# A two-layer graph network: when the square roots of layer two are taken, and which engine scales its last rows

### What does this kernel compute?

```python
edge_index = jnp.stack([src, dst])
h = jnp.maximum(_layernorm(x, axis=-1), 0.0)
x = x + _L0_gnn_ref(h, edge_index, ...)   # layer one: two 128x128 products, mean over links
h = jnp.maximum(_layernorm(x, axis=-1), 0.0)
x = x + _L1_gnn_ref(h, edge_index)        # layer two:
#   deg  = segment_sum(ones, dst);  norm = deg**-0.5 [src] * deg**-0.5 [dst]
#   out  = relu(segment_sum(h[src] * norm, dst))
```

### Which lines change?

Six things, all in layer two. The roots of the next blocks are issued after three rows of a step, not six. The first four blocks have scales of their own, where only the first two had them. GpSimd scales the last gathered row of each fourth block (3, 7, ..., 91: 23 blocks), and the last two rows of the last six blocks (92 to 97). GpSimd's step issues its gathers first, and then does its row. The last block is stored in two halves, even rows and odd rows. A step of VectorE at the start takes fewer statistics, since some are taken ahead of the loop.

```diff
-MID1 = 6
+MID1 = 3
+SINGLES = 4
+LAST_BLOCKS = 6
+POOL_EVERY = 4
-        return 1 if first(place(1, turn, off)[0], 2) else 2 * (off % 2 == 0)
+        return 1 if first(place(1, turn, off)[0], SINGLES) else 2 * (off % 2 == 0)
-    def by_pool(off):
-        return False
+    def by_pool(turn, off):
+        if isinstance(turn, int) and turn * RING[1] + off >= NB - LAST_BLOCKS:
+            return 2 * (turn * RING[1] + off < NB)
+        return int(off % POOL_EVERY == POOL_EVERY - 1)
...
             def store(l, turn, off):
+                if l == 1 and isinstance(turn, int) and i == NB - 1:
+                    for g in range(2):
+                        sp.wait_ge(*((s_even, 1), (y_ready, NB))[g])
+                        sp.dma_start(out[i * (BT * P):NB * (BT * P), :].rearrange("(p j) d -> p j d", p=P)[:, g:BT:2, :],
+                                     made(1, off % HR[1])[:, g:BT:2, :]).then_inc(stored[1][off % HR[1]], 16)
+                    return
...
-            def last_row1(turn, off):
+            def last_rows1(turn, off):
                 i, s, _ = place(1, turn, off)
-                r = ROWS - 1
+                n = by_pool(turn, off)
                 pool.wait_ge(norm_ready[1], lots(turn, off))
                 pool.sem_inc(idx_seen[1], 1)
                 if not first(i, HR[1]):
                     pool.wait_ge(agg_ready, i - HR[1] + 1)
                     pool.sem_inc(idx_seen[1], 1)
-                h = H[1][:, off % HR[1], DRAWS - 1, :]
-                nc.gpsimd.tensor_scalar(h, row(1, s, r), scale[:, s, r:r + 1], shift[:, s, r:r + 1],
-                                        ALU.mult, ALU.add).then_inc(row_scaled, 1)
+                h = H[1][:, off % HR[1], DRAWS - n:DRAWS, :]
+                for r in range(ROWS - n, ROWS):
+                    nc.gpsimd.tensor_scalar(H[1][:, off % HR[1], r - BT, :], row(1, s, r), scale[:, s, r:r + 1],
+                                            shift[:, s, r:r + 1], ALU.mult, ALU.add).then_inc(row_scaled, 1)
                 pool.wait_ge(row_scaled, pool_rows(turn, off))
                 pool.sem_inc(idx_seen[1], 1)
                 nc.gpsimd.tensor_scalar(h, h, 0.0, None, ALU.max).then_inc(row_ready, 1)
...
-                if l == 1 and there(l, turn, off + 1) and by_pool(off + 1):
-                    last_row1(turn, off + 1)
                 gathers(l, turn, off + GATHER_AHEAD)
+                if l == 1 and there(l, turn, off + 1) and by_pool(turn, off + 1):
+                    last_rows1(turn, off + 1)
...
-                    normalise(1, turn, off + 1, range(MID1, ROWS - by_pool(off + 1)))
+                    normalise(1, turn, off + 1, range(MID1, ROWS - by_pool(turn, off + 1)))
...
-                    if by_pool(off):
-                        pe.wait_ge(row_ready, pool_rows(turn, off))
+                    if by_pool(turn, off):
+                        pe.wait_ge(row_ready, pool_blocks(turn, off))
...
                 stats(1, 0, 2, GOT)
+                stats(1, 0, 3, OWN)
+                params(2)
...
+                starting = first(turn, 1) and off == 0
                 if there(1, turn, off + 3):
-                    stats(1, turn, off + 3)
-                n = together(turn, off + 2)
+                    stats(1, turn, off + 3, GOT if starting else range(0, ROWS, 2))
+                n = 0 if starting else together(turn, off + 2)
```

More of the change, by code:

```diff
@@ L133, in together, with pool_blocks @@
             return 0
-        return 1 if first(place(1, turn, off)[0], 2) else 2 * (off % 2 == 0)
-    def by_pool(off):
-        return False
+        return 1 if first(place(1, turn, off)[0], SINGLES) else 2 * (off % 2 == 0)
[3 more added lines that the diff above has]
+        return int(off % POOL_EVERY == POOL_EVERY - 1)
     def own_rows(i):
         return len(range(FIRST_ROWS, i + 1))
+    def pool_blocks(turn, off):
+        if isinstance(turn, int) and turn * RING[1] + off >= NB - LAST_BLOCKS:
+            return own_rows(NB - 1) + (NB - LAST_BLOCKS) // POOL_EVERY + turn * RING[1] + off - (NB - LAST_BLOCKS) + 1
+        return own_rows(NB - 1) + turn * (RING[1] // POOL_EVERY) + (off + 1) // POOL_EVERY
     def pool_rows(turn, off):
-        return own_rows(NB - 1) + turn * (RING[1] // 2) + (off + 1) // 2
+        last = turn * RING[1] + off + 1 - (NB - LAST_BLOCKS) if isinstance(turn, int) else 0
+        return pool_blocks(turn, off) + max(last, 0)
     def lots(turn, off):
-        return 1 if first(place(1, turn, off)[0], 1) else turn * (RING[1] // 2) + off // 2 + 2
+        return off + 1 if first(place(1, turn, off)[0], SINGLES) else turn * (RING[1] // 2) + (off + SINGLES) // 2 + 1
     def schedule(l, eng, step):
@@ L440, in gnn @@
         s_open = sem("banks_opened")
+        s_even = sem("last_even_rows_ready")
         used = dict(idx=(0, 1, 3), got=(0, 2, 3, 4), old=(0, 1, 3), var=(0, 2, 3), sd=(0, 2, 3), msg=(0, 1, 2, 3),
@@ L481, in step @@
                     sp.wait_ge(dis_ready, old + 1)
-                else:
+                elif not isinstance(turn, int) or old < NB - 1:
                     sp.wait_ge(y_ready, place(l, turn, old)[0] + 1)
@@ L521, in _ @@
             for s in range(HR[1]):
-                sp.wait_ge(stored[1][s], 16 * len(range(s, NB, HR[1])))
+                sp.wait_ge(stored[1][s], 16 * (len(range(s, NB, HR[1])) + (s == (NB - 1) % HR[1])))
             def general():
@@ L600, in may_gather @@
                     pool.sem_inc(idx_seen[l], 1)
-                    if l == 1 and by_pool(off):
-                        pool.wait_ge(row_ready, pool_rows(turn, off) - RING[1] // 2)
+                    if l == 1 and by_pool(turn, off - RING[1]):
+                        pool.wait_ge(row_ready, pool_blocks(turn, off - RING[1]))
                         pool.sem_inc(idx_seen[1], 1)
@@ L764, in normalise @@
                                                 bias=shift[:, s, r:r + 1], scale=scale[:, s, r:r + 1])
-                    if r == BT - 1 or r == rows[-1] and r > BT:
+                    if r == BT - 1 or r == rows[-1] and r >= BT:
                         last.then_inc(h_ready[l], 1)
@@ L1326, in stats @@
                     dve.wait_ge(x_loaded[s], uses * 16)
-                in_twos = l == 1 and not first(i, 2)
+                in_twos = l == 1 and not first(i, SINGLES)
                 for r in rows:
@@ L1433, in finish1 @@
                     last.then_inc(y_ready, 1)
+                elif isinstance(turn, int) and i == NB - 1:
+                    last.then_inc(s_even, 1)
             def step0(turn, off):
@@ L1525, in step1 @@
                     inverses1(turn, off + 2, n)
-                if there(1, turn, off + 1) and not (first(turn, 1) and off == 0):
+                if there(1, turn, off + 1) and not starting:
                     select(1, turn, off + 1)
```

### What does the profiler show before the change?

One profiled execution on the slowest core, in us unless ns is written; L12 is line 12 of the kernel. 1 busy time (PEld: TensorE's weight loads), 2 busy tenths in 40 slices (PEclk: granted clock), 3 DMA queues, 4 the chain that ended last, 5 costly groups with the idle time before them and its releaser, 6 DMA issues.

```text
span 1147.3 us, 31287 instructions
## 1 busy us (share of the span) xinstructions
PE 856.4 (75%) x10292; PEld 771.2 (67%) x10292; DVE 1025.0 (89%) x2875; ACT 1051.0 (92%) x2728; POOL 708.9 (62%) x836
## 2 busy tenths in 40 slices
PE   1589999999999999999999993444444454544444
PEld 1478999989999999999899993444444343444433
DVE  7899999999999999999988867898998899899985
ACT  1689999999999999999898984999999999999996
POOL 3756667767767766767555315777666666666650
PEclk6599999999999999999999997555555555555555
DMA  4446666766666666666555563799999999999993
GB/s 126 163 130 190 190 194 199 209 191 202 200 193 206 203 196 195 206 194 205 179 178 178 170 236 115 206 307 300 287 284 294 298 280 297 281 297 284 296 291 152
DMA packets 76794, 252.44 MB, mean 220 GB/s; under 512 B 16114, under 2 KB 16484, under 8 KB 76676
## 3 DMA queue, kind: packets, MB, share of 16 engines
q1 hardware_dynamic: 57412, 210.46, 55.6%
q0 software_dynamic: 19264, 40.48, 14.4%
HBM read 146.50 MB, written 104.37 MB: 219 GB/s over the span
## 4 chain that ended last, share of the span: by engine, by line
PE 48%; ACT 36%; DVE 9%; issue 4%; POOL 1%; DMA 1%; ACTq 0%; DVEq 0%; POOLq 0%; SPq 0%
PE p_O L920 15%; PE p_O L934 13%; ACT p_T L763 13%; ACT p_O L763 12%; ACT work L763 9%; PE p_T L900 8%; PE p_T L881 6%; PE p_O L930 3%; DVE ST L1338 3%; DVE area L1410 1%; PE p_T L856 1%; PE p_T L906 1%; ACT sd L741 1%; POOL X L659 1%; PE p_O L976 1%
## 5 line engine op out<-in xcount | busy, mean ns | idle before, releaser
L763 ACT ACTIVATE work<-X,shift,scale 128x128 f32<-128x128 f32 x1280 | 522.9, 486 | 1.9 <-DVE shift L1385 1.6
L1338 DVE BATCH_NORM_STATS2 ST<-X 128x6 f32<-128x256 f32 x1080 | 374.7, 414 | 10.4 <-DMA X<-x_table,IDX 8.4
L659 POOL DMA_INDIRECT X<-x_table,IDX x294 | 279.6, 951 | 122.5 <-issue 75.6
L659 POOL DMA_INDIRECT X<-in_x,IDX x294 | 289.3, 984 | 101.2 <-issue 70.6
L976 PE MATMUL p_O<-work 32*128 32x128 f32 x1600 | 156.1, 435 | 112.9 <-ACT work L763 112.9
L976 PE MATMUL p_T<-work 32*128 32x128 f32 x1536 | 149.8, 435 | 110.0 <-ACT work L763 110.0
L920 PE MATMUL p_O<-wnT,area 128*128 128x128 f32 x1568 | 217.6, 282 | 7.2 <-DVE area L1410 7.1
L976 PEld LDWEIGHTS p_O<-work 32*128 32x128 f32 x1600 | 135.2, 322 | 127.3 <-issue 102.8
L976 PEld LDWEIGHTS p_T<-work 32*128 32x128 f32 x1536 | 129.8, 322 | 123.0 <-issue 102.2
L934 PEld LDWEIGHTS p_O<-wsT,area 128*128 128x128 f32 x1568 | 206.6, 192 | 7.5
L934 PE MATMUL p_O<-wsT,area 128*128 128x128 f32 x1568 | 207.2, 275 | 0.0
(11 more groups left out here) (162 smaller groups left out, 901.2 us busy)
## 6 DMA issues: line engine op xcount, KB each, us to landing
x_table<-area SPq DMA_DIRECT2D x98, 528.0 KB
X<-x_table SPq DMA_DIRECT2D x98, 528.0 KB, 5.8
X<-in_x SPq DMA_DIRECT2D x98, 512.0 KB, 4.3
out_x<-area SPq DMA_DIRECT2D x98, 512.0 KB
X<-in_x,IDX POOLq DMA_INDIRECT x294, 2.8
X<-x_table,IDX POOLq DMA_INDIRECT x294
es<-in_src SPq DMA_DIRECT2D x1, 488.5 KB, 4.7
ed<-in_dst SPq DMA_DIRECT2D x1, 488.5 KB, 5.4
```

Source lines behind the costliest of these rows:

```text
L659: nc.gpsimd.indirect_dma_start(got(s)[:, k, 0:w], None, table, bass.IndirectOffsetOnAxis(ap=IDX[:, s, k:k + 1], axis=0)).then_inc(gathered ...
L763: last = nc.scalar.activation(o, row(l, s, r), ACT.Relu, bias=shift[:, s, r:r + 1], scale=scale[:, s, r:r + 1])
L1338: last = V.bn_stats(ST[:, s, r:r + 2, :].rearrange("p r k -> p (r k)"), of)
```

### How fast was the old version?

| | before |
|---|---|
| median of 3 runs | 1147.85 us (1147.55 to 1151.46) |
| profiled execution: its own time / its span | 1149.22 us / 1147.3 us |
| busy over the span: PE, DVE, ACT, POOL | 75%, 89%, 92%, 62% |
| layer two, 900 to 1000 us: busy DVE, ACT, POOL | 90.04, 99.96, 65.47 us |
| the same stretch: DMA share, rate | 0.92, 288 GB/s |
| granted clock of TensorE: layer one, layer two | 0.97, 0.50 |

### What did the forecast say?

The bound of layer two was to move from ScalarE to GpSimd: last gather at about 1122 us, six pairs of rows to 1136 us, plus 10.8 us of tail less 0.5 us, is 1146 us; range 1134 to 1155 us.

### Faster or slower?

The kernel now needs 0.94% less time.

The changed kernel takes 1138.51 us (median of 8 runs, 1137.08 to 1139.84), the kernel before 1149.15 us in the same comparison: a ratio of 0.9906, 95% interval 0.9895 to 0.9917, 10.6 us faster. The profiled execution took 1140.54 us, its span 1138.7 us, 8.6 us less than the span before. It was slower than all eight timed runs, so the traces account for some 2 us less than the times.

A forecast was written before the change was run, and what follows sets the result against it.

The forecast's parts named there:

- the case that was priced for the lower end: Layer two: GpSimd's rows slip into gaps, up to 14 us that ScalarE loses come through, about 1134 us; no chance given.
- The step that ScalarE bounds layer two, at 0.386 us a row, 13.5 us for 35 rows: Layer two: ScalarE works back to back at 0.386 us a row; taking 35 rows from it takes away 13.5 us.
- The step that GpSimd becomes the bound, its last gather ending at 1122 us instead of 1110.3 us: Layer two: 23 rows take GpSimd 43 us, 11 to 14 us more than it has, so gathers end about 1122 us.
- A row costs GpSimd 1.6 us and not 1.9 us: GpSimd in layer two: a row takes 0.764 + 0.566 us, with the gaps between an estimated 1.9 us.
- the 31.8 us at which it waited ahead of the staging: GpSimd in layer two: its wait at the staging of indices, 31.8 us, is all it has to spare.
- The six pairs, 13 to 16 us behind the last gather: End of layer two: six pairs of GpSimd rows at 2.2 to 2.6 us each, 13 to 16 us, to 1136 us.
- Earlier roots remove VectorE's waits and count nothing, VectorE not being the limit: Layer two: earlier roots remove VectorE's waits of 39.9 us, but VectorE is not the limit, so nothing is counted.
- Single scales save one or two us at the start: Start of layer two: single scales for blocks 2 and 3 should save ScalarE one or two us.
- The split store saves half a us: Tail behind ScalarE's last row: its 10.8 us stay, less about half a us for the split store.

### Why was the prediction right or wrong?

The forecast was 1146 us with a range of 1134 to 1155 us and "within 0.5%" as the likeliest of three outcomes; measured were 1138.5 us, 0.9% faster. The range held, but not for the reason that the forecast gives for its middle: that rests on GpSimd becoming the limit of layer two, which did not happen. What came is near the case that was priced for the lower end, that GpSimd's rows find room and ScalarE's saving comes through.

**The main cause.** ScalarE, busy 100 us of 100, was relieved of 35 rows at 0.386 us each (one in each fourth block and a pair in each of the last six), and stayed the engine that sets the pace. With the changed kernel's GpSimd rows taken out, the kernel took 1145.85 us against 1150.33 us before, so about 4 us of the 10.6 us are due to the rest of the change and about 7 us to the rows. Between blocks 16 and 88 the traces give the price of a row: 312.3 us with no GpSimd rows, 308.9 us with nine (a row in each eighth block), 305.4 us with eighteen (a row in each fourth block, and no pairs at the end), 0.385 us a row; the changed kernel itself took 306.4 us, with 0.7 us of waits in it.

**The step that ScalarE bounds layer two, at 0.386 us a row, 13.5 us for 35 rows:** right. Not all of the 13.5 us arrived. From block 0 to ScalarE's last row layer two took 430.5 us without GpSimd rows, and less 13.5 us that would be 417.0 us; it took 422.7 us. The 5.7 us between them are in the main ScalarE's new waits for VectorE's finish, 5.6 us in six pieces, which come from GpSimd's late rows: with a row in each eighth block, or with the six pairs alone, there are none. Its waits for statistics became 0.8 us shorter, and 0.9 us more went in pieces too small for any list of waits.

**The step that GpSimd becomes the bound, its last gather ending at 1122 us instead of 1110.3 us:** wrong, and the step that mis-sized the result. The last gather ended at 1109.6 us. Two terms were off. A row costs GpSimd 1.6 us and not 1.9 us: between the end of a gather and the start of the next lie 1.9 us with a row and 0.30 us without, and these 0.30 us were already counted in the 1.25 us of a gather with its gap. Timeline of the changed kernel, GpSimd at a staging of indices and at one row:

```profile
1061.63 0.95 POOL L679 DMA_INDIRECT X<-x_table,IDX  x1 [0.30 <-issue]
1062.58 0.21 POOL L613 COPY IDX<-SRC 128x12 int32 x1
1062.95 0.98 POOL L679 DMA_INDIRECT X<-x_table,IDX  x1 [0.16 <-POOL IDX L613]
...
1086.38 0.95 POOL L679 DMA_INDIRECT X<-x_table,IDX  x1 [0.30 <-issue]
1087.37 0.71 POOL L640 TENSOR_SCALAR work<-X,scale,shift 128x128 f32<-128x128 f32 x1
1088.28 0.54 POOL L644 TENSOR_SCALAR work<-work 128x128 f32<-128x128 f32 x1 [0.20 <-POOL work L640]
1089.21 1.04 POOL L679 DMA_INDIRECT X<-x_table,IDX  x1 [0.40 <-ACT p_O L783]
```

Secondly, GpSimd had more to spare than the 31.8 us at which it waited ahead of the staging. Behind it another 14.4 us were idle before (0.76 us at a typical staging); they shrink to 3.9 us (0.16 us) when GpSimd is not made to wait first. That is 31.8 + 10.5 = 42.3 us of room. The 23 rows took 36 us of it (42.8 us between their gathers, less 23 x 0.30), and longer gathers (971 ns on the mean, not 951) took 294 x 0.020 = 5.9 us: all the room, and nothing beyond. So GpSimd was at its limit at one row in four blocks, with its gathers done no later than before, where the forecast had it 11 to 14 us over. But ScalarE had become faster, and GpSimd could not follow: its last gather ended 26.2 us ahead of ScalarE's last row before, 22.8 us ahead with the six pairs alone, 21.7 us ahead with a row in each eighth block and the pairs, and 17.8 us ahead in the changed kernel.

**The limit itself was real.** With a row in each second block the kernel took 1182.9 us, 33 us slower than before. With a row in each eighth block it took 1139.3 us, as good as with each fourth: the other half of these rows brings nothing that can be measured.

**The six pairs, 13 to 16 us behind the last gather:** right in size (1109.7 to 1124.0 us, 14.3 us), wrong in what follows, since the gathers ended early: the pairs ended 3.5 us ahead of ScalarE's last row. ScalarE's last stretch, behind block 88, became 4.2 us shorter with the pairs alone, and 0.8 us shorter when they were added to the row in each fourth block. There GpSimd's last gather ended 7 us after ScalarE had begun the first of these six blocks (1109.6 and 1102.7 us), and the pairs queue behind it; with the pairs alone it ended 1.1 us ahead of that (1106.3 and 1107.4 us).

**Earlier roots remove VectorE's waits and count nothing, VectorE not being the limit:** wrong in both halves. With the early roots alone VectorE still waited 37.4 us of 39.9 us; the waits went only with a row in each fourth block (6.6 us without the pairs, 5.0 us with them), where VectorE waits for TensorE's sums instead (30.3 us in the changed kernel). But the roots set the moment at which VectorE goes on to its finish, and the finish frees the PSUM banks that ScalarE waits for. The early roots alone took the kernel from 1150.33 to 1147.37 us.

**Single scales save one or two us at the start:** too much. Together with the new order of VectorE's first steps they shortened the first sixteen blocks by 0.8 us, while the early roots lengthened them by 2.3 us; the start as a whole became 1.2 us longer. ScalarE's 2.5 us wait for the statistics of blocks 2 and 3 went, and waits of 0.6, 1.7, 1.2 and 2.2 us came. The last of them comes from GpSimd, which does its gathers first. No run took the single scales, VectorE's new first steps or the new order of GpSimd's step by itself. Timeline of the changed kernel, GpSimd's row of block 3 and what follows from it:

```profile
730.72 0.45 POOL L640 TENSOR_SCALAR work<-X,scale,shift 128x128 f32<-128x128 f32 x1
...
731.96 2.09 PE L996 MATMUL p_T<-work 32*128 32x128 f32 x32 [10.99 <-POOL work L644]
...
734.24 0.69 DVE L1450 SCALAR_TENSOR_TENSOR area<-p_T,X 128x512 f32<-128x512 f32 x1 [3.04 <-PE p_T L996]
...
736.69 0.46 ACT L783 ACTIVATE p_T<-X,shift,scale 128x128 f32<-128x128 f32 x1 [2.15 <-DVE area L1450]
```

**The split store saves half a us:** the wrong sign. From ScalarE's last row to the end it was 10.8 us in both kernels without the split and 11.3 to 11.4 us in all six with it. Up to VectorE's last finish nothing changed (5.68 us before, 5.71 us after); from there to the end it was 5.1 us without the split and 5.6 to 5.7 us with it. The second half can only be issued behind the first, whose issue ends 0.11 us after that finish, and the two issues of the changed kernel are dear: the line of the split store (duration in ns, least, median, most), where the whole store of a block mostly took 350 ns to issue.

```profile
L488 SPq DMA_DIRECT2D out_x<-area x2: 632/654/675, 1132.6 to 1133.3; - x2
```

The later start (0.16 us behind the finish, where it was 0.03 us) and the longer issue (0.63 us, where it was 0.34 us) are 0.4 of the 0.5 us. This is read from the traces; no run took the split out of the changed kernel by itself.

### What carries over to other kernels?

Before moving work to an engine that paces transfers, count its room in its own order of work: waits ahead of an instruction and the idle behind it both shrink when the engine falls behind, and the room used up is paid where its results are awaited, several engines on. Try half the dose: a row in each eighth block did as well as one in each fourth. And a slack engine's wait is free only if nobody waits for what it does next: its length matters less than the moment at which it ends, so look at what starts right behind the engine's next instructions, not only at the list of waits.

### What did the runs show of the hardware that was not expected?

GpSimd's scaling of a row takes 0.45 us in some places and 0.71 us in others. Timeline of the changed kernel, VectorE and GpSimd:

```profile
1070.12 0.68 DVE L1391 TENSOR_TENSOR work<-iota,DL 128x512 f32<-128x512 f32 x1
1070.41 0.71 POOL L640 TENSOR_SCALAR work<-X,scale,shift 128x128 f32<-128x128 f32 x1
```

In 17 of the 23 fourth blocks it takes 0.69 to 0.72 us. In all of these it starts inside VectorE's comparison of two SBUF operands, and ends 0.40 us after VectorE goes on to its next instruction (here at 1070.72 us). In the other six, 0.45 or 0.46 us, VectorE is at statistics or at a finish when it starts. The Trainium skill, page "SBUF — State Buffer", section "Who interferes with whom", has it that a VectorE instruction with two SBUF inputs contends with a GpSimd instruction that reads SBUF, and that the order of issue decides which of the two is held up; this trace agrees (0.71 against 0.45 us, with VectorE first).

The granted clock of TensorE was 0.50 in the whole of layer two before, which is its lower level of 1.2 GHz, and 0.53 to 0.60 in the same stretches after, part of the time at the upper level of 2.4 GHz. TensorE is then less busy with the same work (43.27 against 50.17 us of 100 for 768 products, below): that is what the clock does, not what raised it. What raised it stays open. A pause of TensorE behind GpSimd's row is not enough: from 900 to 1100 us the kernel with the row in each fourth block and no pairs at the end has one of 5.0 us in every four blocks, as the changed kernel has, and stays at 0.50. In the changed kernel the clock is 1.00 from 906.0 to 909.4 us, behind such a pause that ended at 902.5 us; a second pause, of 3.1 us, comes only behind that, so it is not what raised the clock. The faster clock gave nothing back. Two stretches of the kernel without the pairs (us, then the busy us of PE, PEld, DVE, ACT and POOL, the granted clock, the DMA share and the rate), one at 0.55 and one at 0.50:

```profile
800.00:900.00 100.00, 46.54 (x760) 40.46 (x756) 92.14 (x247) 100.00 (x266) 76.44 (x89) 0.55 0.92 299
1000.00:1100.00 100.00, 50.17 (x768) 43.74 (x768) 91.91 (x248) 100.00 (x267) 77.18 (x89) 0.50 0.93 299
```

ScalarE is busy 100 us of 100 in both, and 16 blocks take 67.9 us in each.
